# A selective scan's sum over states: from identity products in PSUM to GpSimd adds in SBUF

## What was changed

The sum over the 16 states leaves TensorE. GpSimd keeps it in a tile ysum of two buffers: the product of state 0 is written straight to it, every later product goes to one of two buffers of hc and is added to ysum one step later (15 adds per block of channels, 60 per row). The signal y_ok counts the adds. VectorE's last step reads ysum in place of PSUM bank 7. The identity products, and the slots in which TensorE did them, are gone.

```diff
-        st, hc = rb("st", [P, RING, T]), rb("hc", [P, RING, T])
+        st, hc, ysum = rb("st", [P, RING, T]), rb("hc", [P, 2, T]), rb("ysum", [P, 2, T])
...
-                def add(i):
-                    c, n = divmod(i, NS)
-                    if n == 0:
-                        if c:
-                            wait1(y_fin, c)
-                        else:
-                            wait1(dtp_out, NC)
-                    wait1(hc_ok, i + 1)
-                    ya_ps.by(mm(ps[:, 7, :], ident[:], hc[:, i % RING, :], start=(n == 0), stop=(n == NS - 1)))
...
                 def finish(c):
-                    wait1(ya_ps, NS * (c + 1))
+                    wait1(y_ok, (NS - 1) * (c + 1))
                     wait1(dug_ok, c + 1)
-                    y_fin.by(stt(uc[:, c, :], uc[:, c, :], dskip[:, c:c + 1], ps[:, 7, :], ALU.mult, ALU.add))
+                    y_fin.by(stt(uc[:, c, :], uc[:, c, :], dskip[:, c:c + 1], ysum[:, c % 2, :], ALU.mult, ALU.add))
...
                     wait1(scan_ok, i + 1)
-                    if i >= RING:
-                        wait1(ya_ps, i - RING + 1)
-                    hc_ok.by(tt(hc[:, i % RING, :], st[:, i % RING, :], bcr[:, i % RING, 1, :], ALU.mult))
+                    if n == 0 and c >= 2:
+                        wait1(y_fin, c - 1)
+                    if n > 2 or c and n:
+                        wait1(y_ok, (NS - 1) * c + max(n - 2, 0))
+                    hc_ok.by(tt(hc[:, n % 2, :] if n else ysum[:, c % 2, :], st[:, i % RING, :], bcr[:, i % RING, 1, :], ALU.mult))
                     if c + 1 < NC:
                         for k in range(CHAIN + 1):
                             if chain_slot(k) == n:
                                 chain(c + 1, k)
+                    if n > 1:
+                        add(c, n - 1)
+                    if n == NS - 1:
+                        add(c, n)
+
+                def add(c, n):
+
+                    wait1(hc_ok, NS * c + n + 1)
+                    if n > 1:
+                        wait1(y_ok, (NS - 1) * c + n - 1)
+                    y_ok.by(tt(ysum[:, c % 2, :], ysum[:, c % 2, :], hc[:, n % 2, :], ALU.add))
```

More of the change, by code:

```diff
@@ L244, in build @@
         xin_ps, xdbl_ps, dtp_ps = signal("xin_ps", NC), signal("xdbl_ps", 1), signal("dtp_ps", NC)
-        ya_ps = signal("ya_ps", STEPS)
         xpad_in, u_ok, xdbl_out, dtp_out = signal("xpad_in", NC), signal("u_ok", NC), signal("xdbl_out", 1), signal("dtp_out", NC)
@@ L249, in build @@
         dbu_ok, scan_ok, y_fin = signal("dbu_ok", STEPS), signal("scan_ok", STEPS), signal("y_fin", NC)
-        dug_ok, hc_ok = signal("dug_ok", NC), signal("hc_ok", STEPS)
+        dug_ok, hc_ok, y_ok = signal("dug_ok", NC), signal("hc_ok", STEPS), signal("y_ok", STEPS - NC)
         hT_ps, k2_ps, v2_ps, k2T_ps = signal("hT_ps", ND), signal("k2_ps", NT), signal("v2_ps", NT), signal("k2T_ps", KV)
@@ L482, in delta @@
                     dtp_ps.by(mm(ps[:, 7, :], dtw[:, c * P:(c + 1) * P], xdbl[0:RK, :], start=True, stop=True))
-                def add(i):
-                    c, n = divmod(i, NS)
-                    if n == 0:
-                        if c:
-                            wait1(y_fin, c)
-                        else:
-                            wait1(dtp_out, NC)
-                    wait1(hc_ok, i + 1)
-                    ya_ps.by(mm(ps[:, 7, :], ident[:], hc[:, i % RING, :], start=(n == 0), stop=(n == NS - 1)))
[L494 to L509, removed]
+                return come_in, x_dbl, delta
             def project1(wait, wait1, r):
@@ L523, in project1, with first_attention @@
                 v1_ps.by(last)
-            def first_attention(wait, wait1, r, steps_of, slot, end):
+            def first_attention(wait, wait1, r):
                 wait1(q1T_out, HB)
@@ L583, in first_attention @@
                         scores1(u + 2)
-                    for i in steps_of(u):
-                        slot(i)
                     if u % 2 == 0:
@@ L593, in first_attention @@
                 scales1(UNITS - 1)
-                end()
                 wait1(attn1T_out, NT)
@@ L611, in second_attention @@
             def second_attention(wait, wait1, r, ahead):
-                come_in, x_dbl, delta, slot, _ = mixer(wait, wait1, r + 1)
+                come_in, x_dbl, delta = mixer(wait, wait1, r + 1)
                 wait(hn_ok, NT)
@@ L702, in second_attention @@
                             scores2(h + 1)
-                        if ahead:
-                            slot(head_slot(h, 0))
                         if h > first:
@@ L718, in second_attention @@
                         pt2_ps.by(flip(h, 3, 5, T - P))
-                        if ahead:
-                            slot(head_slot(h, 1))
                         wait(pt2a_out, 2 * h + 1)
@@ L728, in second_attention @@
                             project(5 + 2 * c, t, t, q2_ps)
-                            if ahead:
-                                slot(gap_slot(c, t))
                     wait(rd2_out, last_head + 1)
@@ L739, in second_attention @@
                                               lambda k: wring[:, j % SLOTS, k, :], G2))
-                        if ahead and c + 1 == KV:
-                            slot(gap_slot(c, t))
             def router(wait):
@@ L761, in _ @@
             wait, wait1 = waits(pe, fixed(-1))
-            come_in, x_dbl, delta, slot, end = mixer(wait, wait1, 0)
+            come_in, x_dbl, delta = mixer(wait, wait1, 0)
             for c in range(NC):
@@ L768, in _ @@
                 delta(c)
-            first_attention(wait, wait1, 0, lambda u: unit_steps(u, False), slot, end)
+            first_attention(wait, wait1, 0)
             with pe.Fori(0, B - 1) as b:
@@ L775, in _ @@
                 router(wait)
-                _, _, _, slot, end = mixer(wait, wait1, b + 1)
-                first_attention(wait, wait1, b + 1, lambda u: unit_steps(u, True), slot, end)
+                first_attention(wait, wait1, b + 1)
             restart()
```

## The program it belongs to

```python
u = silu(causal_conv(ctx @ in_proj_w.T) + conv_b)      # (4, 512 channels, 512 steps)
dt_low, Bm, Cm = split(x_proj_w @ u, [16, 32])
delta = softplus(dt_proj_w @ dt_low + dt_proj_b)
A = -exp(A_log)                                        # (512 channels, 16 states)
# for every time step t and each of the 16 states n:
state[d, n] = state[d, n] * exp(delta[d] * A[d, n]) + delta[d] * u[d] * Bm[n]
y[d] = sum over n of state[d, n] * Cm[n]
y = (y + D[:, None] * u) * silu(z)                     # z is the output of the first layer
```

## Baseline

| | |
|---|---|
| median of three runs | 2860.41 us |
| the profiled execution: its time, its span | 2863.85 us, 2862.0 us |
| TensorE busy (matmul) | 2257.9 us, 79% |
| VectorE busy | 1578.4 us, 55% |
| ScalarE busy | 971.9 us, 34% |
| GpSimd busy | 932.4 us, 33% |
| mean granted TensorE clock | 0.894 of full speed |

### One profiled run, no edit

One profiled execution on the slowest core, in us unless ns is written; L12 is line 12 of the kernel. 1 busy time (PEld: TensorE's weight loads), 2 busy tenths in 40 slices (PEclk: granted clock), 3 DMA queues, 4 the chain that ended last, 5 costly groups with the idle time before them and its releaser, 6 DMA issues. The chain is left out here.

```text
span 2862.0 us, 31871 instructions
## 1 busy us (share of the span) xinstructions
PE 2257.9 (79%) x8079; PEld 1171.6 (41%) x8080; DVE 1578.4 (55%) x2471; ACT 971.9 (34%) x2343; POOL 932.4 (33%) x870
## 2 busy tenths in 40 slices
PE   2576769889998779899969889898789944888880
PEld 1222234444443344444434444454345532444540
DVE  3388855777667467774855677657444420111116
ACT  1244324333454343333723333455233311222220
POOL 0377622546512145544221546512210013000007
PEclk8776779999989899998979999989899966999995
DMA  7233412233332113333211233332101036411117
GB/s 268 82 120 128 150 44 68 81 111 133 131 113 73 48 60 118 104 125 141 101 34 68 74 118 104 129 130 75 44 30 44 1 143 228 159 52 51 59 52 231
DMA packets 109569, 287.75 MB, mean 101 GB/s; under 512 B 14017, under 2 KB 15553, under 8 KB 107217
## 3 DMA queue, kind: packets, MB, share of 16 engines
q1 hardware_dynamic: 104272, 269.00, 27.3%
q0 software_dynamic: 5120, 16.78, 1.8%
HBM read 242.86 MB, written 42.88 MB: 100 GB/s over the span
## 5 line engine op out<-in xcount | busy, mean ns | idle before, releaser
L1402 POOL TENSOR_TENSOR hc<-st,bcr 128x512 f32<-128x512 f32 x256 | 353.9, 1383 | 675.2 <-DVE st L1102 538.0
L492 PE MATMUL ps<-hc,ident 128*128 128x512 f32 x512 | 314.7, 710 | 99.3 <-POOL hc L1402 71.8
L1102 DVE TENSOR_TENSOR_SCAN st<-dA,dBu 128x512 f32<-128x512 f32 x256 | 372.9, 1457 | 30.3 <-issue 0.5
L454 PE MATMUL ps<-wring,xT 128*128 128x512 f32 x768 | 348.4, 604 | 3.3 <-ACT xT L905 3.3
L454 PE MATMUL ps<-wring,attnT 128*128 128x512 f32 x640 | 280.5, 594 | 10.0 <-DVE attnT L1141 6.3
L1097 DVE TENSOR_TENSOR dBu<-du,bcr 128x512 f32<-128x512 f32 x256 | 212.2, 829 | 63.9 <-POOL du L1389 39.2
L820 ACT ACTIVATE dA<-dtv,a_neg 128x512 f32<-128x512 f32 x256 | 182.6, 721 | 161.4 <-POOL du L1389 98.2
L449 PE MATMUL ps<-ident,prob 128*128 128x128 f32 x1280 | 204.0, 289 | 34.6 <-ACT turned L971 29.9
L1755 DVE TENSOR_TENSOR hmid<-gact,ps 128x352 f32<-128x352 f32 x39 | 20.3, 521 | 379.1 <-ACT gact L1683 320.1
L454 PEld LDWEIGHTS ps<-wring,xT 128*128 128x128 f32 x768 | 146.2, 194 | 188.1 <-issue 186.9
L449 PEld LDWEIGHTS ps<-ident,prob 128*128 128x128 f32 x1280 | 160.1, 149 | 121.9 <-issue 70.2
(11 more groups left out here) (187 smaller groups left out, 3439.0 us busy)
## 6 DMA issues: line engine op xcount, KB each, us to landing
bcr<-bc_scratch SPq DMA_DIRECT2D x256, 512.0 KB, 3.7
wring<-in_qw SPq DMA_DIRECT2D x16, 1024.0 KB, 5.1
wring<-in_ow SPq DMA_DIRECT2D x16, 1024.0 KB, 6.2
wgu<-in_wgu SPq DMA_DIRECT2D x8, 1408.0 KB, 6.9
slot_scratch<-x SPq DMA_DIRECT2D x1, 9984.0 KB, 32.6
xin<-slot_scratch SPq DMA_DIRECT2D x39, 256.0 KB, 2.6
y_scratch<-yo SPq DMA_DIRECT2D x39, 256.0 KB, 2.0
wring<-in_kvw SPq DMA_DIRECT2D x8, 1024.0 KB, 8.6
```

What stands on the lines that cost most here:

```text
L454: last = mm(dst, lhs(k), rhs(k), start=(k == 0), stop=(k == n - 1))
L492: ya_ps.by(mm(ps[:, 7, :], ident[:], hc[:, i % RING, :], start=(n == 0), stop=(n == NS - 1)))
L1102: scan_ok.by(nc.vector.tensor_tensor_scan(st[:, i % RING, :], dA[:, i % AHEAD, :], dBu[:, i % 2, :], 0.0, ALU.mult, ALU.add))
L1402: hc_ok.by(tt(hc[:, i % RING, :], st[:, i % RING, :], bcr[:, i % RING, 1, :], ALU.mult))
```

## On the chip

Change in run time: +5.5%.

The changed kernel took 3016.22 us (median of 4 runs, 3003.82 to 3025.24) against 2857.24 us of the kernel before, measured beside it: a ratio of 1.0553, 95% interval 1.0509 to 1.0596. It is 159 us slower; 85 us faster was forecast.

The account below looks back on a forecast made before the run. VectorE was taken to bound the first row's stage (GpSimd after the change), TensorE the later rows. 2860 - 114 (three later rows) + 25 (first row) = 2771 us, say 2772, range 2705 to 2855 us.

Parts of the forecast that it names:

- The adds fit in the idle time of the later rows: Later rows: 60 GpSimd adds per row, 82 us, fit in its idle time, 171 + 64 of 360 us.
- TensorE bounds the later rows: Later rows, 480 to 840 us: TensorE, busy 318.1 of 360 us against VectorE's 250.9, sets the time.
- 40% of 92 us per row is gain, 114 us: Later rows: of 92 us per row counted for removed identity products, about 40% is gain, 38 us, 114 in three.
- GpSimd becomes the bound of the first row, add 25 us: First row's stage: GpSimd goes from 185.0 to 274 of 285 us, becomes the bound and slows VectorE; 25 us added.
- 15 to 20 us more on VectorE per row: Later rows: scans beside a busier GpSimd take longer, 15 to 20 us more per row, VectorE then near 80%.
- The way to the other side that was named: All four rows: scans 0.4 us longer, VectorE bounds later rows, first row grows 45 us; about 2893 us; slower, chance 0.14.

## Afterwards

### Why the prediction was wrong

The main cause: GpSimd does the adds in the same in-order queue as the products with C and the softplus chain, and VectorE can't get more than three steps ahead of that queue. Taking the 240 adds out of the changed kernel brought 3016 us down to 2843 us: they cost 173 us. With powers that hold GpSimd as long (1490 ns against 1453) but move almost no data in their place it took 2959 us, so 115 us are time in the queue, 11 of which adds of 4 columns cost as well (2855 us). The other 58 us go with the data of the adds. Against these 173 us the removal of the identity products gave 14 us. With the identity products kept and the adds done besides, the kernel took 3004 us: then the adds cost 147 us.

The forecast was 85 us faster, the outcome 159 us slower. By the profiled executions 50 us of this miss lie in the first row's part (75 us lost, 25 forecast) and 200 us in the three later rows (86 us lost, 114 gained in the forecast): 101 us of them are the adds, 99 us the gain that didn't come.

- "The adds fit in the idle time of the later rows", 171 + 64 of 360 us busy, was the step that turned the sign: only VectorE's slower operations were counted, and the wait for GpSimd was put at nothing. The adds cost 101 us in the three rows (1703.0 us with them, 1601.7 without). The step used an average. In one stretch of 151 us GpSimd was busy 74%, with add, product and chain operation back to back for several steps; idle time elsewhere in the row doesn't help there, as the ring of three ends the lead.
- "TensorE bounds the later rows" failed too. It was read from 318 of 360 us busy. The later rows are a chain that passes through both: TensorE waits for VectorE's copies and additions, and VectorE (70% busy) has them in one queue with the scans. Without products and adds TensorE's busy time fell by 102 us in three rows and the time by 15; TensorE waited 98 us there for two groups of VectorE instructions that were not among its nine largest waits before. Cutting VectorE's product of delta u and B to 4 of 512 columns, 0.6 us per step, made the otherwise unchanged kernel 73 us faster.
- "40% of 92 us per row is gain, 114 us" was a share without a row behind it. Measured with the adds away it was 15 us in three rows, and 14 in all. That some of the count was overlap and some would turn into waits was right: of the 276 us counted in three rows TensorE spent 165 on identity products alone, and its idle time grew by 87 us. What the step left out is that the other matmuls took 64 us longer, as the granted clock of these rows fell from 0.93 to 0.88. With VectorE's product cut in both kernels the same removal gave 37.5 us in three rows: the size depends on the other engine's queue.
- "GpSimd becomes the bound of the first row, add 25 us" had the right mechanism and the wrong size: 75 us. The sum of busy times said 274 of 285 us. GpSimd was then busy 291 us, as an add took 1.59 us beside VectorE and not 1.49, and its mixer work spread over 337 us, 48 us of them idle: gaps of 0.2 to 0.3 us between its instructions, and waits for scans that its own lateness had held back. The sum of busy times left those out.
- "15 to 20 us more on VectorE per row" nearly held: it grew by 66 us in the three rows (1084.8 to 1151.3), 22 per row, and 39 us in the first row's stage. VectorE didn't come near 80% busy in the later rows, though: it stayed at 1151 of 1703 us, 68%. The way to the other side that was named, scans stretched until VectorE takes over, was the smaller part: the scans grew by 0.23 us in the mean, not 0.4, and the outcome was worse than its 2893 us, since GpSimd's queue wasn't part of it.
- The clock was no term of the sum. TensorE's mean granted clock fell from 0.894 to 0.825. A lower clock alone is not the loss: without products and adds it was 0.850, and that kernel took 2843 us. But it has a share in both parts. It took 64 us of what TensorE was freed of in the three rows, as said, and of the 101 us that the adds cost there TensorE spent 63 idle and 38 on the same matmuls at a lower clock (0.88 to 0.85). Whether those 38 us would have been lost at the full clock too, as waits, stays open.

The Trainium skill, GPSIMD Engine Reference, section 1 (Specifications), states that GpSimd's SBUF interfaces are shared with VectorE, with contention for VectorE instructions that have two SBUF inputs. The trace agrees: the scan, which has two, took 2.07 us beside GpSimd's operations and 1.22 us elsewhere, while VectorE's copy out of PSUM had a median of 659 ns before and after. The same page, section 4.1 (Engine selection), puts elementwise adds of a tile on VectorE, with GpSimd about twice as slow for two inputs; the operations here agree, 0.69 us for VectorE's undisturbed product of 128x512 and 1.26 us for GpSimd's add.

### What to carry to other kernels

Work that is moved off the busiest engine gains only what the next engine's queue lets through. Before counting a removed instruction as gain, follow the engine that it freed to its next wait, and ask whether the instruction that ends it would come any sooner. TensorE, when it then stands idle more, may also run at a lower granted clock, and its other work takes longer (64 us here). And a helper engine that stands between a producer and its ring is judged by its longest dense stretch, not by its mean busy share: GpSimd at 33% had no room for 240 adds of 1.45 us.

### What the runs showed of the hardware

- A GpSimd power of a 128x6 tile took 1490 ns, as long as its add of a 128x512 tile (1453 ns in the kernel's company, 1.26 us undisturbed; the power's median was 1341 ns), and an add of 128x4 took 435 ns. A power is a way to hold the engine without moving data.
- The scan of 128x512 has a mean of 1425 ns beside adds of 4 columns, 1499 ns beside powers, and 1689 ns beside real adds. Beside the powers its median is 1.22 us and its longest 2.33 us.
- TensorE's granted clock in the three rows was 0.93 with the identity products, 0.88 without products and adds, and 0.85 in the changed kernel, with TensorE's busy share at 86%, 81% and 78%.
